# Lightning attention and FFN layer on eight cores: constants on ScalarE's queue, weight pieces one a step, transposes between K and V

**Profiler page.** How to read it: one execution, slowest core, us unless ns; L and a number is a source line. 1 busy time by engine, 2 the same in 40 slices (tenths; PEclk the granted TensorE clock), 3 DMA queues, 4 the chain that set the end, 5 groups by cost and what they waited for, 6 DMA issues and landing times.

```text
span 2186.2 us, 28517 instructions; the slowest of 8 cores (2180.0 to 2186.2 us)
## 1 busy us (share of the span) xinstructions
PE 2094.7 (96%) x10525; PEld 993.6 (45%) x10736; DVE 819.0 (37%) x1305; ACT 288.6 (13%) x434; POOL 263.4 (12%) x476
## 2 busy tenths in 40 slices
PE   2789999999999999999999999999999989999999
PEld 0444545445455444444444444444444434444444
DVE  2555334334345441121322124422312592344432
ACT  0223112112022111111111111111111000000000
POOL 0222233233332000000000000000000000000000
PEclk9999999999999999999999999999999999999999
DMA  7535204222743445444444444444444573656572
GB/s 174 136 106 108 49 11 68 49 42 37 125 78 97 136 116 107 77 76 70 76 73 74 77 77 70 76 77 70 76 77 70 151 213 100 211 170 213 164 220 79
DMA packets 62485, 222.67 MB, mean 102 GB/s; under 512 B 7568, under 2 KB 8080, under 8 KB 58256
## 3 DMA queue, kind: packets, MB, share of 16 engines
q0 software_dynamic: 27648, 100.68, 28.3%
q1 hardware_dynamic: 25488, 103.39, 15.0%
q10 hardware_dynamic: 9216, 16.78, 3.0%
HBM read 304.70 MB, written 16.78 MB: 147 GB/s over the span
## 4 chain that ended last, share of the span: by engine, by line
PE 93%; DMA 2%; DVE 2%; issue 2%; ACT 1%; SPq 0%; DVEq 0%; ACTq 0%
PE pP L507 29%; PE pl L698 20%; PE pg L689 20%; PE p L705 19%; DMA H128s<-H 1%; PE pX L516 1%; PE pg L677 1%; PE pg L676 1%; PE pA L574 1%; ACT xlna L760 1%; DMA w2land<-w_t 1%; SPq L380 0%; DVE mom L872 0%; PE pg L653 0%; PE pl L659 0%
## 5 line engine op out<-in xcount | busy, mean ns | idle before, releaser
L689 PE MATMUL pg<-xln,wb 128*128 128x512 bf16 x1976 | 443.0, 379 | 2.1
L698 PE MATMUL pl<-xln,wb 128*128 128x512 bf16 x1976 | 443.0, 379 | 2.1
L705 PE MATMUL p<-wb,hid 128*128 128x512 bf16 x1819 | 404.0, 381 | 11.8 <-DVE xln L1072 5.6
L1083 DVE TENSOR_TENSOR htmp<-gsil,pl 128x1024 bf16<-128x1024 bf16 x64 | 78.2, 1222 | 655.7 <-PE pl L698 643.7
L689 PEld LDWEIGHTS pg<-xln,wb 128*128 128x128 bf16 x2016 | 197.3, 98 | 237.9
L698 PEld LDWEIGHTS pl<-xln,wb 128*128 128x128 bf16 x2016 | 197.3, 98 | 237.8
L705 PEld LDWEIGHTS p<-wb,hid 128*128 128x128 bf16 x1856 | 181.6, 98 | 233.0 <-issue 18.0
L849 ACT ACTIVATE gsil<-pg 128x1024 bf16<-128x1024 f32 x64 | 65.6, 1024 | 771.1 <-PE pg L689 771.1
L1071 DVE TENSOR_TENSOR wb<-w2land 128x512 bf16<-128x512 f32 x128 | 88.6, 692 | 180.8 <-PE p L705 160.3
L1053 DVE TENSOR_TENSOR hid<-hid 128x1024 bf16<-128x1024 bf16 x160 | 110.5, 691 | 9.7 <-ACT hid L841 0.2
L1054 DVE TENSOR_TENSOR hid<-hid 128x1024 bf16<-128x1024 bf16 x160 | 109.9, 687 | 0.0
(11 more groups left out here) (108 smaller groups left out, 1816.0 us busy)
## 6 DMA issues: line engine op xcount, KB each, us to landing
wb<-w_t POOLq DMA_DIRECT2D x128, 512.0 KB, 6.2
w2land<-w_t SPq DMA_DIRECT2D x128, 512.0 KB, 4.2
xland<-xa SPq DMA_DIRECT2D x8, 1024.0 KB, 12.5
xland<-x SPq DMA_DIRECT2D x8, 1024.0 KB, 6.0
xs<-x SPq DMA_DIRECT2D x8, 1024.0 KB, 8.8
xp_s<-xs SPq DMA_DIRECT2D x8, 1024.0 KB, 5.9
xlna<-wo_t POOLq DMA_DIRECT2D x8, 512.0 KB, 17.0
xln<-xp_s ACTq DMA_DIRECT2D x16, 256.0 KB, 16.4
```

The costliest lines, as they stand in the source:

```text
L689: mm = e.matmul(pg[par][:, HALF[half]], wb1[par][:, k * 128:(k + 1) * 128], xln[:, col(k, half)], start=(k == 0), stop=(k == 15))
L698: mm = e.matmul(pl[par][:, HALF[half]], wb3[par][:, k * 128:(k + 1) * 128], xln[:, col(k, half)], start=(k == 0), stop=(k == 15))
L705: return e.matmul(p8[tc][:, :], hid[:, hs:hs + 128], w2_tile(mblk, d, p), start=(at == 0), stop=(at == 63))
L1083: e.tensor_mul(htmp[par][:, :], gsil[par][:, :], pl[par][:, :]).then_inc(s("gated"), 1)
```

**Timings so far.**

| what | value |
|---|---|
| time before, median of 3 (lowest to highest) | 2187.03 us (2186.76 to 2187.22) |
| the profiled execution: its time, its span | 2187.87 us, 2186.2 us |
| spans of the 8 cores | 2180.0 to 2186.2 us |
| mean granted TensorE clock by core | 0.998 to 0.999 |
| TensorE busy (matmul) | 2094.7 us, 96% |
| VectorE, ScalarE, GpSimd busy | 819.0, 288.6, 263.4 us |
| TensorE busy in 0 to 40, 40 to 60, 60 to 80, 80 to 100 us | 0.00, 15.09, 15.68, 15.68 us |
| TensorE busy in 100 to 120, 120 to 140, 140 to 200 us | 15.76, 17.71, 55.40 us |
| TensorE busy in 300 to 700 us | 397.53 us |
| share of the 16 DMA engines in 0 to 20, 20 to 40, 80 to 100, 100 to 120 us | 0.88, 1.02, 0.94, 0.32 |

**Task.**

```python
# x: (4, 2048, 2048); 16 heads of 128; chunks of C = 128 rows
q, k, v = rotary(x @ Wq), rotary(x @ Wk), x @ Wv
def step(kv, qkv):                    # over the chunks of a sequence
    qi, ki, vi = qkv
    inter  = (qi * q_decay) @ kv
    intra  = ((qi @ ki.T) * dmask) @ vi
    kv_new = r_C * kv + (ki * k_decay).T @ vi
    return kv_new, inter + intra
attn = rms_norm(attn, rms_w) @ Wo
hidden = fwht(silu(x @ W1.T) * (x @ W3.T))
out = hidden @ W2.T
# layer: x = x + attn(layernorm(x)); x = x + ffn(layernorm(x))
```

**Modification.** Three things, all in the attention part. The nine constants are issued by ScalarE's queue at its start, no more by SyncE's between the second and third rows of x, and the mask tables of group 0 follow the eighth load of x. Weights are issued by GpSimd one piece (a quarter of a block) in a step, no more a block or two at once; the first K and V blocks stay as they were. In the first eight steps of group 0 the transposes of the next rows stand between the K and the V products instead of behind the V products, and ScalarE places them ahead of the next `root`.

```diff
@@ sync_program
-        load_x(0)
-        load_x(1)
-        for dst, src in ((idents, id_h), (cosp, cosp_h), ... (H128s, H128_h)):
-            e.dma_start(out=dst[:, :], in_=src.ap()).then_inc(s("consts_landed"), 16)
-        load_tables(0)
-        for n in range(2, 16):
+        for n in range(16):
             load_x(n)
+            if n == 7:
+                load_tables(0)
@@ gpsimd_program
+        def load_piece(src, block, c, dst, name):
+            cut = slice(c * 2048, (c + 1) * 2048)
+            e.dma_start(out=dst[:, cut], in_=src.ap()[block][:, cut]).then_inc(s(name), 16)
+        def load_next(g, x):
+            if g == 0 and 1 <= x <= 4:
+                load_piece(wq_h, 0, x - 1, WQ[0], "wq_landed")
+            if g and x < 4:
+                if x == 0:
+                    e.wait_ge(s("proj_mm"), own(g - 1, 7, 0) + 1)
+                load_piece(wq_h, g, x, WQ[g], "wq_landed")
+            first = 5 if g == 0 else 4
+            if x == first and g:
+                e.wait_ge(s("proj_mm"), own(g - 1, 7, 2) + 1)
+            if g < 3 and first <= x < first + 4:
+                load_piece(wk_h, g + 1, x - first, WK[g + 1], "wk_landed")
+            if g < 3 and first + 4 <= x < first + 8:
+                load_piece(wv_h, g + 1, x - first - 4, WV[g + 1], "wv_landed")
+            if g == 3 and 4 <= x < 8:
+                load_piece(wo_h, 2, x - 4, WO[2], "wo_landed2")
...
@@ in the steps of gpsimd_program
-                if p == 0 and g:
-                    e.wait_ge(s("proj_mm"), own(g - 1, 7, 2) + 1)
-                    load_block(wq_h, g, WQ[g], "wq_landed")
-                if p == 3 and g == 0:
-                    load_block(wq_h, 0, WQ[0], "wq_landed")
...
+                load_next(g, p)
...
-                if m == 2 and g < 3:
-                    load_block(wk_h, g + 1, WK[g + 1], "wk_landed")
-                    load_block(wv_h, g + 1, WV[g + 1], "wv_landed")
...
+                load_next(g, 8 + m)
@@ tensor_program
                 if p:
                     add_to_state(g, p - 1)
+                if g == 0:
+                    turn_normed("ln1", p + 1, xn[(p + 1) % 2])
                 if p == 0:
                     e.wait_ge(s("wv_landed"), 64 * (g + 1))
                 project(ahead(g, p, 1), lambda k: xlna[:, of_chunk(k, p)], WV[g])
                 if g and p == 0:
                     score(8 * g - 1)
-                if g == 0:
-                    turn_normed("ln1", p + 1, xn[(p + 1) % 2])
@@ scalar_program
+        for dst, src in ((idents, id_h), (cosp, cosp_h), ... (H128s, H128_h)):
+            e.dma_start(out=dst[:, :], in_=src.ap()).then_inc(s("consts_landed"), 16)
         e.wait_ge(s("eps_set"), 1)
...
                 if g == 0:
+                    place_normed("ln1", p + 1, xlna if p < 7 else xln, (p + 1) % 8)
                     root("ln1", p + 2)
-                    place_normed("ln1", p + 1, xlna if p < 7 else xln, (p + 1) % 8)
```

More of the change, by code:

```diff
@@ L374, in load_tables @@
             e.dma_start(out=qds[:, :], in_=qd_h.ap()[g]).then_inc(s("masks_landed"), 16)
-        load_x(0)
-        load_x(1)
-        for dst, src in ((idents, id_h), (cosp, cosp_h), (sinp, sinp_h), (kds, kd_h), (r128s, r128_h),
-                         (cosm, cosm_h), (sinm, sinm_h), (rmsc, rmsc_h), (H128s, H128_h)):
-            e.dma_start(out=dst[:, :], in_=src.ap()).then_inc(s("consts_landed"), 16)
-        load_tables(0)
-        for n in range(2, 16):
+        for n in range(16):
             load_x(n)
+            if n == 7:
+                load_tables(0)
         for g in range(1, 4):
@@ L417, in gpsimd_program @@
     def gpsimd_program(e):
[L418 to L421, removed]
+        def load_piece(src, block, c, dst, name):
[17 more added lines that the diff above has]
+                load_piece(wo_h, 2, x - 4, WO[2], "wo_landed2")
+            if g == 3 and 8 <= x < 12:
+                load_piece(wo_h, 3, x - 8, WO[3], "wo_landed3")
+            if g == 3 and x == 8:
+                e.wait_ge(s("proj_mm"), ahead(3, 7, 1) + 1)
+            if g == 3 and 8 <= x < 12:
+                load_piece(wo_h, 0, x - 8, WO[0], "wo_landed0")
+            if g == 3 and 12 <= x < 16:
+                load_piece(wo_h, 1, x - 12, WO[1], "wo_landed1")
         def rotate(n, j, dst):
@@ L442, in carry @@
                              ).then_inc(s("state_decayed"), 1)
-        load_block(wk_h, 0, WK[0], "wk_landed")
-        load_block(wv_h, 0, WV[0], "wv_landed")
+        for c in range(4):
+            load_piece(wk_h, 0, c, WK[0], "wk_landed")
+        for c in range(4):
+            load_piece(wv_h, 0, c, WV[0], "wv_landed")
         e.wait_ge(s("consts_landed"), 16 * 9)
@@ L451, in gpsimd_program @@
                     carry(g - 1, 14)
-                if p == 0 and g:
-                    e.wait_ge(s("proj_mm"), own(g - 1, 7, 2) + 1)
-                    load_block(wq_h, g, WQ[g], "wq_landed")
-                if p == 3 and g == 0:
-                    load_block(wq_h, 0, WQ[0], "wq_landed")
-                if p == 2 and g == 3:
-                    load_block(wo_h, 2, WO[2], "wo_landed2")
-                    load_block(wo_h, 3, WO[3], "wo_landed3")
+                load_next(g, p)
                 if p >= 2:
@@ L471, in gpsimd_program @@
                     carry(g, 8 + m - 2)
-                if m == 2 and g < 3:
-                    load_block(wk_h, g + 1, WK[g + 1], "wk_landed")
-                    load_block(wv_h, g + 1, WV[g + 1], "wv_landed")
-                if m == 1 and g == 3:
-                    load_block(wo_h, 0, WO[0], "wo_landed0")
-                    load_block(wo_h, 1, WO[1], "wo_landed1")
+                load_next(g, 8 + m)
                 e.wait_ge(s("state_mm"), 15 * g + 8 + m - 1)
@@ L792, in rms_root @@
             e.activation(out=orstd[:, t:t + 1], in_=olg[:, t:t + 1], func=AF.Exp, scale=-0.5).then_inc(s("rms_rstd"), 1)
+        for dst, src in ((idents, id_h), (cosp, cosp_h), (sinp, sinp_h), (kds, kd_h), (r128s, r128_h),
+                         (cosm, cosm_h), (sinm, sinm_h), (rmsc, rmsc_h), (H128s, H128_h)):
+            e.dma_start(out=dst[:, :], in_=src.ap()).then_inc(s("consts_landed"), 16)
         e.wait_ge(s("eps_set"), 1)
```

**Estimate beforehand.** It took the start and the first group's eight first steps to count, TensorE hardly idling behind them: 12.5 + 15 - 3 = 24.5 us, with one or two more 26 us, so 2161 us, range 2150 to 2172.

**Effect.** The kernel now needs 0.52% less time.

The changed kernel takes 2175.9 us (median), the kernel before 2186.99 us in the runs beside it: a ratio of 0.9948, interval 0.9929 to 0.9968. That is 11 us faster, where 26 were predicted (2161 us, range 2150 to 2172). One of the four executions, at a lower clock on half of the cores, is left out of the comparison.

A forecast was written before the change was run, and what follows sets the result against it.

The forecast's parts named there:

- the account of the steps: Steps 1 to 7 of the first group: transposes between K and V hide ScalarE's placing, 15 us gained, less 3 for x.
- The term for the start: Start of the kernel: constants land earlier, so the K product of step 1 begins at about 45 instead of 57.63, 12.5 us gained.
- With the constants on a queue of their own I expect them near 25 us and K(0) near 30.: Start: the last constant, landed at 41.3 before, comes near 25 us; the first K product, at 44.83 before, begins near 30.
- V(0) then waits for its weights, the last piece about 40.: Start: V's last weight piece lands at about 40 us, so V(0) runs to 44 and K(1) follows at about 45.
- this danger: Slow side: x rows and V's weights land 10 us later, first steps take 12 us, end near 2195 us; slower 0.02.
- Seven waits of 2.16 us are 15, less 3 for x.: Steps 1 to 7: seven idle waits of TensorE for ScalarE's placing vanish, 15 us; 3 us off for late x landings.
- One or two more from GpSimd's issues no longer coming eight at once.: Weight loading: GpSimd issuing single pieces instead of eight at once gains one or two us more.
- the danger (x and weights at once): First steps: x has two landing buffers and now a weight piece beside it in every step; 3 us taken off.

**Why the prediction was wrong: the constants landed later, not earlier.**

The direction was right, and the account of the steps was right in size. The term for the start had the wrong sign, and that is nearly all of the 15 us between the 2161 forecast and the 2175.9 measured: the K product of step 1 was to start 12.5 us earlier, and it started 3.3 us later (59.5 instead of 56.2 us, mean over the cores).

**The main cause, by stretch.** K and V below are the products with the key and value weights, K(0) and V(0) those of step 0; TensorE can't start before all nine constants have landed. The kernel gained 11 us: it lost 5.1 us before the first K product, because the constants landed later, and won 15.8 us in the first eight steps of the first group (1.8 in step 0, 14.0 in steps 1 to 7; means over the cores). Nothing changed behind them.

**"With the constants on a queue of their own I expect them near 25 us and K(0) near 30."** This step failed; no row of the kernel before was given for the 25 us. On ScalarE's queue the last constant was issued 4.0 us earlier and landed 4.2 us later (45.5 against 41.3 on the slowest cores; 46.0 against 40.9 as means over the eight), and the first K product began at 49.5 instead of 44.4 (mean). The reason is who stands beside whom. Before, the third and fourth block of x (2 MB) stood behind the constants and the mask tables in one queue. Now they stood behind nothing, were issued at about 20 us, and took their share of DMA engines that were already full (1.03 busy from 20 to 42 us). Two kernels show it. With the constants back on SyncE's queue the first K product began at 44.7 us and the kernel took 2172.07 us. With them on ScalarE's queue, but the third block of x held until they had landed, it began at 44.2 and the kernel took 2171.35 us. So the queue itself costs nothing; it just does not make the transfers faster. The Trainium skill says so, in DMA: Bandwidth & Descriptors, section "Issuing engines are not separate DMA queues": such DMAs "ultimately run on the same 16 DMA engines and interleave with each other"; the last constant landed at 42.1 us from SyncE's queue and at 41.4 from ScalarE's, and this agrees. Without the two blocks of x beside them the constants would still not have come near 25 us: they landed at about 41 in both kernels. The mask tables, which the change took out of the same stretch, made no difference to be seen: with them late and the constants back on SyncE's queue K(0) began at 44.7, against 44.4 before.

**The size of a constant was no guide.** In the changed kernel the constants land in order of issue, from the third on each 3 to 6 us after the one before: a table of 8 KB 4.3 us behind its predecessor (26.9 against 22.6), one of 128 KB 6.2 us behind its own (33.1 against 26.9). 0.6 MB took 45 us. With V's weights kept back until the constants had landed, they were done at 34.0. Each is 128 small rows, and the rows seem to wait their turn beside the big packets of weights and x; that they take turns is argued, not shown. The Trainium skill, in DMA: Bandwidth & Descriptors, section "Queues, rings and completion order", has each DMA engine going round its queues a packet at a time, which would give this picture; the runs show the waiting beside other traffic, not the turn itself.

**"V(0) then waits for its weights, the last piece about 40."** It landed at 45.6, for the same reason (it had been 40.4 before), so even early constants would have met it. With TensorE waiting only for the identity, the one constant that its transposes need, the first K product began at 28.9 us, as the prediction had hoped, but V(0) at 47.1: the kernel took 2170.39 us, a ratio of 0.9915 against 0.9948. The prediction had read V's landing from a trace in which 2 MB of x were queued behind the constants, and carried it over to one in which they were not. It had named this danger itself: that three queues share the engines, V's weights land 10 us later and x then holds every first step at 12 us. Half of that came: V's weights landed 5 us later, but the steps stayed at 8.1 to 8.6 us.

**"Seven waits of 2.16 us are 15, less 3 for x."** 12 expected for steps 1 to 7, 14.0 measured. The mechanism holds: a step takes 8.1 to 8.3 us instead of 10.1 (means), since ScalarE's copy into place now runs behind V's product. The 3 us taken off for x were too much, since x came late mainly in step 6 (8.6 us on average). A small part of the 14.0 us is clock, which the prediction left out: in the kernel before, one K product took 5.1 to 5.3 us instead of 3.4 to 3.6 on three of the eight cores, with a granted clock of 0.83 from 64 to 74 us on the slowest core, and in the changed kernel none did. That is 1.7 us on such a core and 0.6 as a mean.

**"One or two more from GpSimd's issues no longer coming eight at once."** The loading piece by piece gave more than this, and in another way. With the transposes moved alone, and constants and whole weight blocks as before, the stretch from the first K product to that of the core's first own chunk, where the eight steps end, took 74.4 us. It was 83.5 before and is 67.7 in the changed kernel. So of the 15.8 us the transposes gave 9.1 and the rest of the change 6.7. Of these 6.7, 6.4 are the block of Q's weights: issued whole in step 3, in the otherwise changed kernel, it brought back the late x (13.3 us to land) and steps 4 and 5 of 13.0 and 10.2 us; the stretch took 74.1 us and the kernel 2182.6. The 4.8 us more in step 4 are the wait for x. The 2.0 us more in step 5 are the lower clock behind it: TensorE had been idle for 5.35 us on the slowest core, the granted clock was 0.59 from 98 to 104 us, and the K product of step 5 took 5.65 us instead of 3.6. The prediction had seen the danger (x and weights at once) but charged it to the single pieces; it was the whole block that would have done the harm at the shorter step. In the later groups, where steps have no x to wait for, single pieces gave nothing that the traces show: from the first own chunk to the end of the span it is 2055.1 us before and 2055.7 after.

In sum: +5.1 (constants later), -9.1 (transposes), -6.7 (nearly all of it Q in pieces) is -10.7, and the medians differ by 11.1 us. So the constants' loss ate most of what the pieces gave: with the transposes moved alone the ratio to the kernel before was 0.9953, hardly above the 0.9948 of all three parts together, and the two intervals (0.9937 to 0.9968, 0.9929 to 0.9968) don't separate them.

**What to carry to other kernels.**

When the DMA engines are full, a transfer put on another queue does not come sooner; ask which transfers it leaves behind in the old queue, because those come forward and take its place. Read a landing time together with what was queued behind it, and don't carry it over to another order. A shorter step makes a burst of weights dangerous that the longer step had hidden, so these two parts of the change belong together: in the first eight steps the transposes gave 9.1 us alone, and 15.8 with Q's weights in pieces. And a wait of TensorE can cost more than its length: after 5 us of idling, 16 products took 2 us longer.

**What the runs showed of the hardware.**

- Nine constants of 8 to 128 KB, 0.6 MB in all, took from 1.1 to 45.5 us beside weights and x, and to 34.0 us when 2 MB of weights on chip (V's four pieces of 512 KB) were kept back.
- In the kernel whose TensorE waits for the identity alone, TensorE was idle for 12.07 us up to 48.05 us. Its granted clock was 0.74 from 34 to 46 us and 0.63 from 46 to 56, and 14 products took 5.47 us; at the full level 16 take 3.45 from start to start.
- A shorter wait did it too: with Q's block whole, idling of 3.6 to 5.8 us on the eight cores was followed by 16 products in 5.0 to 6.5 us. Before the change, waits of about 2 us in every step were followed by such a slow product once on three of the cores.
- The first 16 products of the changed kernel (slowest core) took 6.56 us although the granted clock reads 1.00 there (6.50 before). What slows them isn't shown by the column, and no run was made for it.
- Not tried: TensorE waiting for the identity alone and the third x block held, in one kernel.
